# A graph attention layer on one core: a five times longer TensorE loop body, and the weights transposed one step later

### What does this kernel compute?

```python
def _L0_gnn_ref(h, src, dst, W, attn_l, attn_r, W_res):
    hv = h.reshape(n, H, DIN)
    ft = jnp.einsum('nhd,od->nho', hv, W)
    a1 = jnp.sum(ft * attn_l, axis=-1)
    a2 = jnp.sum(ft * attn_r, axis=-1)
    e = jax.nn.leaky_relu(a1[src] + a2[dst], negative_slope=NEG_SLOPE)
    m = jax.ops.segment_max(e, dst, num_segments=n)
    m = jnp.where(jnp.isfinite(m), m, 0.0)
    w = jnp.exp(e - m[dst])
    denom = jax.ops.segment_sum(w, dst, num_segments=n)
    alpha = w / jnp.maximum(denom[dst], 1e-16)
    msg = alpha[:, :, None] * ft[src]
    agg = jax.ops.segment_sum(msg, dst, num_segments=n)
    res = jnp.einsum('nhd,od->nho', hv, W_res)
    return jax.nn.relu((agg + res).reshape(n, H * DOUT))

h = jnp.maximum(_layernorm(x, axis=-1), 0.0)
x = x + _L0_gnn_ref(h, src, dst, W, attn_l, attn_r, W_res)
```

### Which lines change?

TensorE's loop body holds five rounds of 30 tiles, so that its loop runs twice (a round that is left over is written out behind it); the loops of the other engines stay. `turn_alpha` moves from the end of step j = 1 to step j = 2, behind the transposes of that tile's rows. On VectorE, `statistics` of the tile three steps ahead now comes before `alphas` in step j = 2.

```diff
+TURNS = 5
...
                     if j == 0 and last.exists():
                         keep_a2T(last)
+                    if tile(i, k + S_LEAD).exists():
+                        statistics(i, k + S_LEAD)
                     if j == 2 and last.exists():
                         alphas(last)
-                    if tile(i, k + S_LEAD).exists():
-                        statistics(i, k + S_LEAD)
...
                         transposes(i, k)
                     if j == 0 and last.exists():
                         turn_a2(last)
+                    if j == 2 and last.exists():
+                        turn_alpha(last)
                     if there(agg):
                         aggregate(agg)
...
                         output(i, k - OUT_LAG)
-                    if j == 1 and last.exists():
-                        turn_alpha(last)
                     if j == 4 and tile(i, k).exists():
                         project_a2(i, k)
 
             slots(0, range(BODY * TILES))
-            with pe.Fori(1, WHOLE) as i:
-                slots(i, range(BODY * TILES))
+            with pe.Fori(0, (WHOLE - 1) // TURNS) as i:
+                for n in range(TURNS):
+                    slots(i * TURNS + (n + 1), range(BODY * TILES))
+            for n in range((WHOLE - 1) % TURNS):
+                slots(WHOLE - (WHOLE - 1) % TURNS + n, range(BODY * TILES))
             slots(WHOLE, range(LEFT * TILES + OUT_LAG))
```

### What did one profiled run look like?

One profiled execution on the slowest core, in us unless ns is written; L12 is line 12 of the kernel. 1 busy time (PEld: TensorE's weight loads), 2 busy tenths in 40 slices (PEclk: granted clock), 3 DMA queues, 4 the chain that ended last, 5 costly groups with the idle time before them and its releaser, 6 DMA issues.

```text
span 2366.7 us, 132517 instructions
## 1 busy us (share of the span) xinstructions
PE 2093.6 (88%) x55180; PEld 1899.7 (80%) x55180; DVE 1651.5 (70%) x4662; ACT 1286.0 (54%) x2688; POOL 1438.7 (61%) x1440
## 2 busy tenths in 40 slices
PE   2889998998998998999998998998988989999887
PEld 1688888888887887888887888887888878888887
DVE  6667776776776676776776776776776776767663
ACT  0555555555555555565555555555555555555553
POOL 4656665665665666666666665665666666666652
PEclk7899999999999999999999999999999999999999
DMA  3456665565655555565565565665665565555552
GB/s 116 127 176 191 194 192 168 187 196 169 192 179 179 181 182 181 182 195 179 181 194 179 184 193 175 189 192 174 194 190 175 190 192 179 179 178 185 179 173 99
DMA packets 159693, 422.48 MB, mean 179 GB/s; under 512 B 27700, under 2 KB 38569, under 8 KB 159036
## 3 DMA queue, kind: packets, MB, share of 16 engines
q1 hardware_dynamic: 133564, 335.17, 42.1%
q0 software_dynamic: 25472, 78.11, 12.9%
HBM read 303.95 MB, written 155.81 MB: 194 GB/s over the span
## 4 chain that ended last, share of the span: by engine, by line
PE 76%; issue 10%; ACT 6%; DVE 4%; POOL 2%; DMA 0%; POOLq 0%; ACTq 0%; DVEq 0%
PE gp L999 22%; PE tp L941 19%; PE op L1013 12%; PE op L1017 10%; PE soft_bank L961 6%; PE soft_bank L978 5%; ACT heT L546 2%; ACT hT L538 2%; DVE own L767 1%; DVE s L769 1%; PE soft_bank L988 1%; ACT gT L554 1%; PE soft_bank L968 1%; POOL g_in L468 1%; PE soft_bank L982 1%
## 5 line engine op out<-in xcount | busy, mean ns | idle before, releaser
L737 DVE SCALAR_TENSOR_TENSOR x_in<-op,x_in 128x384 f32<-128x384 f32 x790 | 401.9, 550 | 437.5 <-PE op L1017 431.0
L461 POOL TENSOR_SCALAR hn<-x_in,rstd,shift 128x768 f32<-128x768 f32 x395 | 386.7, 979 | 434.4 <-DVE shift L730 393.7
L1013 PE MATMUL op<-wres_bd,hT 64*64 64x64 f32 x18960 | 628.9, 223 | 17.0 <-issue 13.5
L1017 PE MATMUL op<-w_bd,gT 64*64 64x64 f32 x18960 | 610.5, 219 | 13.5 <-issue 12.3
L538 ACT ACTIVATE hT<-tp 128x384 f32<-128x384 f32 x790 | 346.0, 488 | 484.3 <-PE tp L941 482.1
L1013 PEld LDWEIGHTS op<-wres_bd,hT 64*64 64x64 f32 x18960 | 524.9, 134 | 84.9 <-issue 73.7
L999 PE MATMUL gp<-onehot,g_in 128*128 128x160 f32 x3792 | 586.5, 305 | 6.3 <-issue 5.5
L468 POOL TENSOR_TENSOR g_in<-g_in,alpha 128x768 f32<-128x768 f32 x316 | 463.9, 1469 | 165.8 <-DVE alpha L779 165.8
L999 PEld LDWEIGHTS gp<-onehot,g_in 128*128 128x128 f32 x3792 | 540.9, 194 | 9.5 <-issue 8.5
L1017 PEld LDWEIGHTS op<-w_bd,gT 64*64 64x64 f32 x18960 | 525.5, 135 | 20.9 <-issue 18.7
L554 ACT COPY gT<-gp 128x480 f32<-128x480 f32 x632 | 322.5, 562 | 380.8 <-PE gp L999 380.8
(11 more groups left out here) (117 smaller groups left out, 1348.0 us busy)
## 6 DMA issues: line engine op xcount, KB each, us to landing
x_in<-in_x SPq DMA_DIRECT2D x395, 384.0 KB, 4.1
out<-x_in SPq DMA_DIRECT2D x395, 384.0 KB, 2.9
locq<-loc_dram SPq DMA_DIRECT2D x79, 160.0 KB, 3.7
segq<-seg_dram SPq DMA_DIRECT2D x79, 129.0 KB
g_in<-in_x,idx POOLq DMA_INDIRECT x316, 4.8
v<-v_dram SPq DMA_DIRECT2D x1, 384.0 KB
seg_dram<-seg SPq DMA_DIRECT2D x2, 129.0 KB, 2.0
loc_dram<-win_near SPq DMA_DIRECT2D x2, 64.0 KB, 1.7
```

The lines of the kernel that those rows point to most:

```text
L461: nc.gpsimd.tensor_scalar(hn[:, t.ring(2), :], x_in[:, t.ring(X_RING), :], rstd[:, at, 0:1], shift[:, at, 0:1], ALU.mult, ALU.add).then_in ...
L737: v.scalar_tensor_tensor(rows_of[:, a], op[:, a, 0:HALF].rearrange("p (q d) -> p q d", d=D), 0.0, rows_of[:, a], ALU.max, ALU.add).then_in ...
L1013: mm(op[n, a, D * p:D * p + D], hT[d, p, at_h + D * b:at_h + D * b + D], wres_bd[d, d], start=True, stop=False)
L1017: last = mm(op[n, a, D * p:D * p + D], gT[d, p, at_g + D * b:at_g + D * b + D], w_bd[d, d], start=False, stop=True)
```

### How long did it take before?

| | before |
|---|---|
| median of three runs | 2379.68 us |
| the profiled execution | 2368.52 us, span 2366.7 us |
| TensorE busy (matmul) | 2093.6 us, 88% |
| VectorE busy | 1651.5 us, 70% |
| ScalarE busy | 1286.0 us, 54% |
| GpSimd busy | 1438.7 us, 61% |
| the chain that ended last | PE 76%, issue 10%, ACT 6%, DVE 4%, POOL 2% |

### Faster or slower?

New time over old: 1.0524, so slower.

| | before | after |
|---|---|---|
| median | 2378.82 us (2376.25 to 2383.33) | 2502.86 us (2501.94 to 2508.04) |
| ratio, with its 95% interval | | 1.0524 (1.0502 to 1.0546) |
| span of the profiled execution | 2366.7 us | 2506.2 us |
| TensorE busy (matmul) | 2093.6 us, 88% | 2170.7 us, 87% |
| TensorE idle (span less busy) | 273.1 us | 335.5 us |

The kernel is 5.2% slower, 124 us. The predicted 2500 us was 3 us off. Between the two profiled executions, which lie 140 us apart, TensorE is idle for 62 us more, and it is also busy for 77 us more with the same 55,180 matmuls. The forecast had only the first kind of loss in its sum.

What follows compares the result with a forecast made beforehand. The prediction took TensorE, busy 88% of the span, to bound the kernel. It summed 2380 us + 146 us for later aggregations - 22 us for fewer jumps = 2504 us, and predicted 2500 us, range 2440 to 2570.

Steps and rivals of the forecast that it cites:

- A loss of 1.9 us in each of 77 groups: TensorE's aggregation starts 1.9 us later per group, waiting for GpSimd's weighed rows behind VectorE's later alphas: 146 us over 77 groups.
- The clock, left out of the sum: TensorE's clock might also fall in the new 2.9 us wait before aggregation, taking the kernel towards 2600 us.
- Moving the transposes removes the 1.0 us wait: In each group's second tile TensorE waits for VectorE's last scan, 78.5 us in all; the third tile's row transposes remove most.
- Nine jumps less, 2.5 us each: The longer body removes nine of TensorE's ten backward jumps, saving an estimated 2.5 us each, 22 us in all.
- The strongest way to faster: Statistics fill VectorE's waiting time, so alphas are hardly later; kernel takes about 2275 us; chance of over 0.3% faster 0.10.

### Why was the prediction right, and which of its terms were off?

**The main cause is VectorE's order.** VectorE now works out the statistics of a later tile before it makes the alphas. GpSimd waits for the alphas to weigh the gathered rows, and TensorE for these to aggregate them. That two-line swap alone, in the kernel before, took the time from 2382 to 2474 us. The changed kernel with only this swap undone took 2331 us, below the kernel before. So the new order costs 172 us in the changed kernel, and the longer loop body and the later transposes do not cost the time; together they paid 51 us. Of the 172 us, 89 us are left when TensorE's new wait is filled with work so that its clock holds (2331 to 2419 us), and 83 us are the slow clock behind that wait.

The forecast read this chain from the timeline of before: the weighing had 0.9 us to spare, and 2.6 us of statistics were put ahead of it, so the aggregation should begin 1.9 us later. It did. From the transposes of the weights to the aggregation, in one group of each kernel:

| kernel | us | clock behind it |
|---|---|---|
| before | 4.48 | full |
| before, with the new order alone | 6.39 | full |
| changed | 6.38 | about half |
| changed, with the wait filled | 6.30 | full |
| changed, with the old order | 3.71 | full |

**The chain was read rightly, but that the total came within 3 us is luck: two terms were wrong in opposite directions.** The delay of the aggregation was counted in full, and the slow clock behind it not at all. The steps from kernel to kernel, from medians:

| step | forecast | measured |
|---|---|---|
| longer TensorE body (2381.6 to 2346.0) | -22 us | -36 us |
| later transposes and new order, clock held by filling the wait (2346.0 to 2419.4) | +146 us | +73 us |
| the clock falls in the new wait (2419.4 to 2502.9) | 0 in the sum | +83 us |
| all | +124 us | +121 us |

- *A loss of 1.9 us in each of 77 groups.* The later start was right where it was read, but it is not all lost. The forecast had TensorE wait 2.9 us a group for the weighed rows; in the changed kernel it was 2.5 us, 76 times. And waits elsewhere shrank. With the order alone, the new wait was 126 us and TensorE's idle time grew by 101 us only, as waits for issue at row transposes, score projection and output products fell by some 23 us. That a stall gives the other engines time to run ahead would explain it, but was not tested. With the clock held, the loss was half of the forecast.
- *The clock, left out of the sum.* The forecast named it as the way to about 2600 us, because it had seen the clock fall at the loops' turns, and then counted nothing for it. In the changed kernel an idle stretch of 2.71 us was followed by two stretches of 2 us at a granted clock of 0.56 and 0.59, near the lower of TensorE's two levels (1.2 GHz instead of 2.4), and the aggregation took 3.48 us instead of 1.79; over 79 groups the first aggregation took 2.2 us or more in 60. When the same wait was filled with sixteen products whose result is overwritten, the kernel took 2419 us instead of 2503. So this slow work is on the path that sets the end, and nothing later absorbs it. The Trainium skill, on the page "TensorE: Matmul & The Clock Gate", section "Loop structure matters more than you think", warns that a matmul behind a long DMA wait runs cold. The trace shows the same behind a wait for GpSimd, at 0.56 to 0.59.
- *Moving the transposes removes the 1.0 us wait.* Most of it goes: with the longer body and the old order, 73.3 us of waiting became 16.3 us. But beside the longer body alone this gave about 16 us only. The trace of that kernel shows where other waits grew: TensorE for VectorE's copy of the projected scores from 12.3 to 40.0 us, and VectorE for the loads of x from 48.0 to 101.5 us. Which of these holds the rest was not tested.
- *Nine jumps less, 2.5 us each.* The longer body alone gave 36 us (interval 25 to 47 us), about 4 us a jump. The direction holds. But the forecast had TensorE's transposes wait for the rows that GpSimd makes behind its own jump, and they do not: in the changed kernel they begin at 400.54, while GpSimd's rows of that turn take until 401.30. What still holds TensorE there is VectorE's jump, for 1.93 us, and the clock, which the forecast hoped might hold, still falls: the aggregation behind it takes 3.25 us.
- *The strongest way to faster* was that VectorE would have waited anyway, so that the statistics cost nothing. It did not come about: before the change the alphas followed soon after the transposed weights (ended at 311.99, the weights transposed at 309.98), and GpSimd's idle time ahead of the weighing rose from 1.86 us to 4.54 us.

### What carries over to other kernels?

When two pieces of work on one engine change places, follow the piece that moves back to whoever waits for it, and compare its delay with the slack at the far end, not with the load of the engine: VectorE was only 70% busy and still set the pace. A stall of a few microseconds on TensorE can have two prices, the wait and the slow clock behind it: here 89 and 83 us. Look in the trace of before whether stalls were followed by a lower granted clock, and put it into the sum with the share of groups in which you expect it. Do not multiply a stall of one group by all groups without a look at the waits that the stall will hide.

### What did the hardware show?

- In one group of the kernel with the new order alone, an idle stretch of 1.75 us left TensorE's granted clock at 1.00. One of 2.71 us in the changed kernel was followed by 0.56, and one of 3.79 us at a turn of the loops (before) by 0.50.
- The length of the stretch does not decide it alone. In the changed kernel 75 first aggregations stood behind idle stretches of 1.77 to 3.63 us: 58 took 2.2 us or more and 17 about 1.9 us, and stretches of 2.71 us are among both. With the new order alone, 11 of 73 behind 1.3 to 2.3 us were slow, and at the turn of the changed kernel 0.50 followed 1.93 us. What else decides it was not tried.
- Useless products in the gap took 83 us off the time.
- A jump back at the end of a body of 30 tiles leaves an engine idle for microseconds: before the change 3.79 us on TensorE, 3.39 us on VectorE and 2.70 us on GpSimd at the same turn. The Trainium skill, "Advanced Engine Details and Errata", section "Control Flow Timing", gives about 51 ns for a branch and about 108 ns for a compare and branch. The idle time measured at these turns is more than twenty times that, so the branch alone does not account for it; what the rest is was not tried. With the jump gone from TensorE at nine of ten turns, its idle time for issue at the row transposes fell from 48.7 to 11.1 us and the kernel took 36 us less.
